# Three edits to the order of work in a four-layer graph network on one core: a pacing constant, one mix product, one bank copy

**Trace summary.** The page is one execution under the profiler, slowest core; times in us unless marked ns, Lnnn a source line. Parts: engine busy times, 40 slices in busy tenths (PEclk is TensorE's granted clock), DMA queues, the critical chain, the costliest instruction groups (busy, mean ns, idle before and its releaser), DMA issues.

```text
span 536.5 us, 6800 instructions
## 1 busy us (share of the span) xinstructions
PE 525.2 (98%) x2276; PEld 369.9 (69%) x2276; DVE 403.8 (75%) x885; ACT 171.6 (32%) x360; POOL 142.9 (27%) x135
## 2 busy tenths in 40 slices
PE   8999999999999999999999999999999999999995
PEld 6655555457888888888774864567688888888643
DVE  7899999889788989355577977997887715790165
ACT  6999898570021022220120000542353000121100
POOL 3000000094319404032234900663400480000021
PEclk9999999999999999999999999999999999999999
DMA  8824000000202012000000000000010500000012
GB/s 287 282 80 156 2 2 0 2 0 1 42 11 107 1 20 79 0 1 1 1 0 0 1 0 2 0 0 1 8 73 0 138 0 1 0 2 0 1 59 101
DMA packets 13511, 19.63 MB, mean 37 GB/s; under 512 B 4257, under 2 KB 4513, under 8 KB 13474
## 3 DMA queue, kind: packets, MB, share of 16 engines
q1 hardware_dynamic: 13474, 19.16, 11.4%
HBM read 17.05 MB, written 2.11 MB: 36 GB/s over the span
## 4 chain that ended last, share of the span: by engine, by line
PE 73%; DVE 14%; ACT 6%; issue 4%; POOL 1%; DVEq 1%; POOLq 0%; ACTq 0%
PE bank L937 14%; PE bank L764 13%; PE bank L941 12%; PE bank L782 11%; PE bank L993 8%; PE bank L838 4%; ACT apart L1099 3%; DVE count L1369 3%; PE bank L643 3%; PE bank L655 2%; DVE hot_key L1353 1%; DVE wk_rows L1564 1%; DVE xs L1502 1%; PE bank L965 1%; DVE stats L1493 1%
## 5 line engine op out<-in xcount | busy, mean ns | idle before, releaser
L545 POOL TENSOR_TENSOR rstd<-veps,mhalf 128x1 f32<-128x1 f32 x32 | 22.3, 696 | 175.4 <-DVE veps L1495 172.6
L782 PE MATMUL bank<-adj,y_hi 128*128 128x512 f32 x128 | 50.8, 397 | 0.0
L782 PE MATMUL bank<-adj,y_lo 128*128 128x512 f32 x128 | 50.7, 396 | 0.0
L1502 DVE SCALAR_TENSOR_TENSOR xs<-bank,dinv,xs 128x512 f32<-128x512 f32 x23 | 16.9, 748 | 43.9 <-PE bank L838 30.5
L1369 DVE TENSOR_TENSOR count<-bank,count 128x160 f32 x128 | 41.4, 323 | 5.7 <-issue 2.9
L1099 ACT ACTIVATE apart<-col_lo,edge_key 128x128 bf16<-128x128 int16 x128 | 44.0, 396 | 0.7 <-PE bank L675 0.7
L582 POOL TENSOR_SCALAR mask<-count 128x1024 bf16<-128x1024 uint16 x8 | 23.5, 2932 | 49.8 <-DVE peak L1714 42.1
L1353 DVE TENSOR_TENSOR hot_key<-col_key,key 128x320 bf16<-128x320 int16 x128 | 35.3, 317 | 0.3
L687 PEld LDWEIGHTS bank<-hot_key,lo_near 128*128 128x128 bf16 x128 | 12.2, 98 | 33.4 <-issue 25.2
L647 PE MATMUL bank<-w_sb,x0t 128*128 128x512 f32 x64 | 33.1, 604 | 0.8 <-ACT wqt L1093 0.6
L1106 ACT ACTIVATE lo_far<-apart,ones 128x256 bf16<-128x256 bf16 x64 | 32.0, 501 | 0.0
(11 more groups left out here) (290 smaller groups left out, 1239.2 us busy)
## 6 DMA issues: line engine op xcount, KB each, us to landing
w_sb<-in_L_gnn_W_dram SPq DMA_DIRECT2D x3, 1024.0 KB, 5.6
xs<-in_x_dram SPq DMA_DIRECT2D x2, 1024.0 KB, 7.0
v_sb<-in_L_gnn_W_dram SPq DMA_DIRECT2D x2, 1024.0 KB, 6.6
out_dram<-xs SPq DMA_DIRECT2D x7, 256.0 KB, 2.0
w_sb<-in_L_gnn_weight_dram SPq DMA_DIRECT2D x4, 256.0 KB, 6.0
wq_sb<-in_L_gnn_Wq_dram SPq DMA_DIRECT2D x1, 1024.0 KB, 10.4
wk_sb<-in_L_gnn_Wk_dram SPq DMA_DIRECT2D x1, 1024.0 KB, 12.9
wq_rows<-in_L_gnn_Wq_dram SPq DMA_DIRECT2D x1, 1024.0 KB, 7.8
```

Of the source, the lines that this page charges most:

```text
L782: mm = pe.matmul(to, y[part][:, k, f * P:(f + 1) * P], m[:, k, half], start=n == 0 and part == 0 and m is mat, stop=n == NB - 1 and part = ...
```

**Timings so far.**

| | before |
|---|---|
| median of 3 runs | 538.34 us (537.99 to 541.56) |
| the profiled execution's own time | 538.34 us |
| its span in the trace | 536.5 us |
| busy TensorE (PE) | 525.2 us, 98% |
| busy VectorE (DVE) | 403.8 us, 75% |
| busy ScalarE (ACT) | 171.6 us, 32% |
| busy GpSimd (POOL) | 142.9 us, 27% |
| the chain that ended last, by engine | PE 73%, DVE 14%, ACT 6%, issue 4% |
| granted TensorE clock | 0.999 |

**Computes.**

```python
x = layernorm(x + L0(x))   # 0/1 adjacency (symmetric) + eye, scaled by 1/sqrt(degree): adj @ (x @ W) + b
x = layernorm(x + L1(x))   # three GCN convolutions, segment sums over counted edges
x = layernorm(x + L2(x))   # graph attention, below
x = layernorm(x + L3(x))   # two GCN convolutions with a relu between

def L2(x):
    q, k, v = x @ Wq + bq, x @ Wk + bk, x @ Wv + bv
    adj = zeros((N, N)).at[src, dst].set(1.0)
    a = q @ k.T / sqrt(512)
    a = a * adj + (1 - adj) * -1e6
    return softmax(a, axis=-1) @ v
```

**Change tried.** It raises the credit that a group of the count brings to the pieces from 1230 to 1270. It moves product M5 of the first pair of tiles behind the transposes of tile 3. And on ScalarE it moves the copy `first_mix(0)` ahead of the exponents of tile 2.

```diff
-SHARE = 1230
+SHARE = 1270
@@ TensorE, layer2
                 turn_probs(2)
                 mixes(0, ("M2", "M6"))
                 scores(2, ("M3", "M4"))
-                mixes(0, ("M5",))
                 turn_probs(3)
-                mixes(0, ("M7",))
+                mixes(0, ("M5", "M7"))
                 scores(3, ("M1",))
@@ ScalarE
             quotients(1)
             copy_probs(1)
+            first_mix(0)
             exponents(2)
-            first_mix(0)
             quotients(2)
             copy_probs(2)
```

**Predicted.** The prediction took TensorE to bound attention, and three engines to share the limit in the count. It added 1.35 (copy), 0.2 (M5) and 0.7 us (constant) to 538.34, giving about 540.5 us, range 538.6 to 542.2.

**Effect.** The kernel now needs 0.76% more time.

| | before | after |
|---|---|---|
| median | 538.30 us (20 runs, 537.99 to 541.56) | 542.15 us (20 runs, 540.40 to 546.79) |
| ratio, 95% interval | | 1.0076 (1.0061 to 1.0090) |
| the profiled execution's own time, its span | 538.34 us, 536.5 us | 541.98 us, 540.2 us |
| busy TensorE | 525.2 us | 526.3 us |
| mean granted clock of the profiled execution | 0.999 | 0.995 |

The kernel became slower: the medians are 3.85 us apart (0.72%), and the ratio of the table, 0.76%, would be 4.1 us. The changed kernel also spreads more widely. (Lines past 1024 moved up by one: L1466 after is L1467 before, L965 is the same line in both.)

What follows compares the result with a forecast made beforehand.

Steps and rivals of the forecast that it cites:

- TensorE bounds attention, so what delays the transposes of tile 2 reaches the end.: Attention: TensorE is busy without a gap from its transposes of tile 2 on, so any delay to them reaches the end.
- The copy, ahead of the exponents, delays the transposes of tile 2 by 1.35 us.: Attention: the copy waits for M4, so exponents start 1.9 us later and quotients end at about 354.15 instead of 352.80 us.
- the forecast moment: Attention: the exponents of tile 2 were to start at 351.34 us, which is 350.97 plus 0.37 us for the copy.
- The move of M5 makes TensorE wait about 0.2 us at tile 3.: Attention: M5 no longer covers the quotients of tile 3, so the transposes wait about 0.2 us.
- The larger constant costs 0.7 us within the count.: Count: TensorE limits around 46 to 66 us, where larger pieces cost 0.5 us, and perhaps 0.2 us more later.
- What the larger constant takes away behind the count hides under the links: no gain.: Behind the count: two to three pieces leave 2.81 us of work hidden under the count's end and the links; no gain.
- The sum of 2.25 us.: Whole kernel: 1.35 + 0.2 + 0.7 = 2.25 us on 538.34 us, about 540.5 us.
- the slower case: Over 1% slower, about 543.9 us: TensorE binds the count throughout (2.6 us), tile 3 waits 1.7 us; chance 0.05.

**Why the prediction was wrong: right in its direction, too small in its size.**

The change made the kernel slower (542.15 against 538.30 us, 3.85 us; ratio 1.0076). The main cause is two new stretches of idle TensorE: one of 1.7 us behind the count, which costs nothing by itself but is followed by a fall of TensorE's clock and 1.6 us of loss, and one in attention of 2.1 us, where TensorE waits for quotients at two tiles.

- *TensorE bounds attention, so what delays the transposes of tile 2 reaches the end.* Right. The distance between the two traces stays at 3.79 us from 419 us to the last instruction.
- *The copy, ahead of the exponents, delays the transposes of tile 2 by 1.35 us.* The mechanism was right and the size nearly so: 1.17 us in the trace, 0.97 us with this edit alone on the chip. The exponents started 0.1 us ahead of the forecast moment (0.27 us behind the start of the copy, whose own time is 0.37 us), and from there to the end of the quotients it took 2.68 instead of 2.8 us.
- *The move of M5 makes TensorE wait about 0.2 us at tile 3.* This step failed. It cost 0.98 us in the changed kernel. The forecast let VectorE shift as a whole with the copy. But its last sum of the probabilities, moved by 1.2 us, fell into GpSimd's step for the mask and took 1.52 instead of 0.68 us, and mask, maximum, exponents and quotients of tile 3 came 0.85 us later than forecast. With M5 ahead of the transposes that would have been hidden: the move alone cost nothing (538.23 us), the copy alone 0.97 us, both together 2.12 us. With GpSimd's step cut to 64 of 1024 columns the sum took 0.72 us and both edits together 0.63 us less. The Trainium skill, page "SBUF — State Buffer", section "Who interferes with whom", states that a VectorE instruction with two inputs in SBUF contends with a GpSimd instruction that reads SBUF, and that the order of issue decides which of them is held up. The traces agree for this step: the sum began 0.49 us after it and ended 0.53 us after it, and where such a sum began first (374.59 against 374.62 us, kernel before), the sum kept 0.69 us and GpSimd's step took 1.56 instead of 1.05. They do not agree throughout: of two sums that began within GpSimd's other step (L582, kernel before), one took 1.41 us (at 350.02 us) and one 0.69 us (at 373.38 us). Why is not shown.
- *The larger constant costs 0.7 us within the count.* This step failed, in its mechanism. TensorE is busy for 20.00 of 20.00 us from 46 to 66 us with the larger constant and 19.44 before, but VectorE was as busy (19.19 in both), and the count's end moved by 0.07 us. With the constant alone changed, the first product behind the count's links started at 104.68 us, against 104.72 before. That a cost was forecast for the constant at all was luck: there is one, but of another cause and in another place. With the larger constant kept but the last three pieces left behind the count, the time was 538.76 against 538.22 us, and the ratio's interval holds no difference (1.0001, 0.9989 to 1.0014).
- *What the larger constant takes away behind the count hides under the links: no gain.* There was no gain, but this step failed too: no gain was taken to mean no cost. Those 2.81 us of products kept TensorE busy. Without them it was busy for 3.83 instead of 5.34 us between 98 and 104 us, and the granted clock fell to a mean of 0.57 from 104 to 108 us, where TensorE alone sets the pace. The constant alone cost 1.6 us (539.90 us), all of it behind the first links.
- *The sum of 2.25 us.* In its place: 1.6 (clock) + 1.2 (tile 2) + 1.0 (tile 3) = 3.8 us, against 3.85 measured. The two halves were also measured apart: 1.62 us for the constant and 2.12 us for attention. The forecast time of 540.5 us was exceeded by 1.65 us. Its range ends at 542.2 us, 0.05 us above the median; a change of 4.1 us, as the ratio of 1.0076 gives, lies beyond it. Both missed terms fell on the same side. (The terms of the slower case, 1.35 + 1.7 + 2.6 us on 538.34, come to 544.0 us and not to 543.9.)

Most of the spread goes with the clock. Over 43 executions of the changed kernel:

| mean granted clock | executions | time, us |
|---|---|---|
| 0.997 to 0.998 | 7 | 540.40 to 540.81 |
| 0.995 to 0.996 | 27 | 541.69 to 544.05 |
| 0.992 to 0.993 | 9 | 543.11 to 546.79 |

The seven in which the clock hardly fell took 0.1 to 0.5 us more than the kernel with the edits of attention alone (540.29 us). The mean includes the end of the kernel, where TensorE has nothing left to do and a low clock costs nothing, so it is a mark of the fall and no measure of it. What stays open is why the clock falls in some executions and not in others of one and the same program. With 14 filler transposes in the idle stretch the mean clock was still 0.994 in five of 11, and the median (539.85 us) stayed where it was; so filling that stretch is not shown to be a cure, while holding the three pieces back removed 1.1 of the 1.6 us. Where the three slowest executions of the changed kernel (over 546 us) lost their time was not seen either, as no profile shows one.

**What to carry to other kernels.**

Work that hides behind another engine is not free to remove: where TensorE stands idle just ahead of a stretch that it bounds, look at the granted clock of that stretch, not only at the waits. Before moving a product that seems to cover nothing, ask what it covers once the other edits are in; two edits that cost 1.0 us and nothing alone cost 2.1 us together. And when an edit shifts a VectorE sum of two tiles in SBUF, look at what GpSimd does at its new time: here that took 0.85 us.

**What the runs showed of the hardware that was not expected.**

- The fall came after modest idleness. Between 98 and 104 us TensorE was busy for 3.83 us by the trace (1.72 us fully idle, then eight short transposes spread over 2.55 us), and then the clock had a mean of 0.57 over the 4.00 us from 104 to 108 us, of which TensorE was busy for 3.79. That is some 3.4 us at the lower level.
- The time at which TensorE reaches full speed at the start is not fixed: in the kernel before, eight transposes at 7.91 us took 1.09 us; in the profile of the kernel with 14 filler transposes behind the count, the same eight at 9.06 us still took 1.92 us, and all behind them came 2.0 us late, although the granted clock is shown as 1.00 in both, so that column does not show the slow start.
- A VectorE sum of 0.68 us took 1.52 us when it began inside a GpSimd step of 1.48 us, and 0.72 us when that step was cut to 64 columns (0.68 us). Beside another GpSimd step of 2.77 us (371.76 to 374.53 us, kernel before) a like sum kept its 0.69 us.
